# A three-layer graph network on one core: the edge attributes' product moved beside layer A, and the gated layer's normalisations rearranged

### Which function is being tuned?

```python
def _gin_conv(x, src, dst, W1, b1, W2, b2):
    agg = jax.ops.segment_sum(x[src], dst, num_segments=N)
    h = x + agg
    h = jax.nn.relu(h @ W1 + b1)
    return h @ W2 + b2
...
def _L1_gnn_ref(e, a, src, dst, Ws, bs, Wd, bd, Wa, ba, Wm, bm, W1, b1, W2, b2, gamma, beta):
    gate_logits = e[src] @ Ws + bs + (e[dst] @ Wd + bd) + (a @ Wa + ba)
    msg = jax.nn.sigmoid(gate_logits) * (e[src] @ Wm + bm)
    agg = jax.ops.segment_sum(msg, dst, num_segments=e.shape[0])
    h = jax.nn.silu(jnp.concatenate([e, agg], axis=-1) @ W1 + b1)
    upd = h @ W2 + b2
    x = e + upd
    mu = jnp.mean(x, axis=-1, keepdims=True)
    var = jnp.mean((x - mu) ** 2, axis=-1, keepdims=True)
    return (x - mu) * jax.lax.rsqrt(var + LN_EPS) * gamma + beta
edge_index = jnp.stack([src, dst])
x = _layernorm(x + relu(_gin_conv(relu(_gin_conv(x, A's weights)), B's weights)))
x = _layernorm(x + _L1_gnn_ref(x, edge_attr_128, src, dst, ...))
```

### Which lines change?

Layer A: x is handed over in a second form, features first (`node_tiles`), and VectorE adds it to the sums while it copies them out of PSUM, where TensorE had added it by transposes. In every second step of A, TensorE multiplies one edge tile's attributes by Wa, ScalarE copies the product out of PSUM, and it is stored in DRAM (`weighed`). A's second matrix product uses two PSUM banks in turn instead of four. Layer C: the stored product is read back and added to the logits by four transposes instead of the matmul with Wa. ScalarE now does the first normalisation of both groups of a unit, VectorE the multiplication by gamma and the residual of both, one unit later than ScalarE's part; the second normalisation is done two units later than before. Selection matrices have four buffers, and both of a unit are built in the unit before it. The read-back of messages is issued before the load of node rows.

```diff
@@ -120,6 +120,12 @@
     return np.ascontiguousarray(tiles.reshape(TILES * D, TILE))
 
 
+def node_tiles(x):
+
+    tiles = np.stack([x[group_base(g):group_base(g) + GROUP].reshape(P, J, D).transpose(2, 1, 0) for g in range(GROUPS)])
+    return np.ascontiguousarray(tiles.reshape(GROUPS * D, GROUP))
+
+
 def pair_constants():
 
...
@@ -239,19 +246,20 @@
         index = [sb(f"index{u}", [P, 2, J], I32) for u in range(SLOTS)]
         tile_index = [sb(f"tile_index{u}", [P, 2, J], I32) for u in range(UNITS)]
         src_idx, dst_idx = ([i[:, c, :] for i in index] for c in range(2))
-        sel = [sb(f"sel{s}", [P, J, P]) for s in range(2)]
+        sel = [sb(f"sel{s}", [P, J, P]) for s in range(SLOTS)]
         hT = [sb(f"hT{s}", [P, J, P]) for s in range(2)]
         hid = [sb(f"hid{s}", [P, J, P]) for s in range(2)]
 
-        ysum = sb("ysum", [P, BODY, J, D])
+
+        ysum = sb("ysum", [P, SLOTS + BODY, J, D])
         y, y2 = ysum[:, 0:SLOTS], ysum[:, SLOTS:]
-        norm1 = sb("norm1", [P, SLOTS, J, D])
         srcT = sb("srcT", [P, J, P])
         dstT = sb("dstT", [P, J, P])
         attT = [sb(f"attT{u}", [P, J, P]) for u in range(UNITS)]
         gate = sb("gate", [P, J, P])
         half_msg = sb("half_msg", [P, J, P])
         msgT = sb("msgT", [P, J, P])
+        weighed_rows = [srcT, dstT, gate, half_msg]
         msg = sb("msg", [ROWS, D])
         aggT = sb("aggT", [P, J, P])
...
+        A = {**layer_sems("a", GIN + " y"), "x": x, "w1": weights["W1a"], "b1": bias["b1a"], "w2": weights["W2a"], "norm": False, "any": False, "no": 0, "banks": 2, "sels": 2}
         B = {**layer_sems("b", GIN + " y stats chain normed", outs=BODY), "res": slot_sems("b_res", BODY),
-             "x": h1, "w1": weights["W1b"], "b1": bias["b1b"], "w2": weights["W2b"], "b2": brow_bf["b2b"], "norm": True, "any": False, "no": 1}
...
-
+             "msgs": slot_sems("c_msgs", UNITS), "blocks": slot_sems("c_blocks"), "stored": slot_sems("c_stored"), "x": x1, "any": False, "no": 2, "sels": SLOTS}
+
+
+        T = {"stored": slot_sems("t_stored", UNITS), **sems("t", "product copied")}
+        TILES_IN = [len(range(s, TILES, UNITS)) for s in range(UNITS)]
         A_any, B_any, C_any = ({**L, "any": True} for L in (A, B, C))
         G = sems("any", "filled zero turn index wide across same again repeats keep rows att summed old new scattered")
...
@@ -346,6 +357,10 @@
 
         def member(pair, i):
             return (pair[0], 2 * pair[1] + i)
+
+        def weighed_at(r, u, L):
+
+            return (r, u // 2) if L["no"] == 0 and not L["any"] and u % 2 == 1 else None
 
         def run_units(eng, step, lead, lag, begin=0):
...
 
             def edge_sums(L):
                 if L["no"] == 2:
-                    v.memset(norm1[0:ROWS, 0, 0, :], 0.0).then_inc(G["zero"], 1)
+                    v.memset(y2[0:ROWS, 0, 0, :], 0.0).then_inc(G["zero"], 1)
                 with dve.Fori(0, ROW) as t:
                     n = tile_no(L, t)
...
@@ -656,13 +672,17 @@
                     if not L["norm"]:
                         if now := group_at(r, u, 0):
                             dve.wait_ge(L["agg"], upto(*now))
-                            v.tensor_copy(hT[u % 2][:], by_j(banks[u % 2])).then_inc(L["hT"], 1)
+                            if L["any"]:
+                                v.tensor_copy(hT[u % 2][:], by_j(banks[u % 2])).then_inc(L["hT"], 1)
+                            else:
+                                dve.wait_ge(L["in"][u], 16 * (now[0] + 1))
+                                v.tensor_tensor(hT[u % 2][:], by_j(banks[u % 2]), xin[u][:], ALU.add).then_inc(L["hT"], 1)
                         stage_index(group_at(r, u, -SLOTS), L)
                         build(group_at(r, u, -2), L)
                         if last := group_at(r, u, 3):
                             lr, lu = last
                             dve.wait_ge(L["mm2"], upto(lr, lu))
-                            v.tensor_tensor(xres[lu][:], by_j(banks[4 + lu % SLOTS]), b2a[:].to_broadcast([P, J, D]), ALU.add).then_inc(L["y"], 1)
+                            v.tensor_tensor(xres[lu][:], by_j(banks[4 + lu % L["banks"]]), b2a[:].to_broadcast([P, J, D]), ALU.add).then_inc(L["y"], 1)
                         return
 
...
@@ -701,10 +721,8 @@
 
             def step_c(C, r, u):
                 tile, pair, last, after = unit_at(r, u, -AHEAD), unit_at(r, u, 0), unit_at(r, u, 1), unit_at(r, u, -1)
-                chain = last or unit_at(r, u, 2)
-                no = unit_number(r, u)
+                scaled, old, gone = unit_at(r, u, 2), unit_at(r, u, 3), unit_at(r, u, 5)
                 mine, other = LN[u % 2], LN[(u + 1) % 2]
-                gone = unit_at(r, u, 3)
 
                 def first_sum(g, stats):
                     s = g[1] % SLOTS
@@ -713,49 +731,45 @@
                     dve.wait_ge(C["y"], upto(*g))
                     row_stats(y[:, s], stats, C["stats"])
 
+                def second_stats(i):
+                    if scaled:
+                        g = member(scaled, i)
+                        dve.wait_ge(C["y2"], upto(*g))
+                        row_stats(y2[:, g[1]], other["stats"][:, 1, i], C["stats2"])
+
                 waits = []
                 if last:
                     first_sum(member(last, 1), mine["stats"][:, 0, 1])
                     waits.append(("stats", upto(*member(last, 1))))
-                if old := unit_at(r, u, 2):
+                if old:
                     waits.append(("stats2", upto(*member(old, 1))))
-                scales = Scales(mine if chain else None, no, C, 2 * PAIR, waits, off=J)
-                if pair:
-                    build(member(pair, 1), C, scales.go)
-                moments = mine["stats"][:].rearrange("p n g t (e s) -> p (n g t e) s", s=3)
-                if last:
-
-                    a, b = member(last, 0), member(last, 1)
-                    sa, sb_ = a[1] % SLOTS, b[1] % SLOTS
-                    for j in range(J):
+                if gone:
+                    waits.append(("out", upto(*member(gone, 1))))
+                scales = Scales(mine if last or old else None, unit_number(r, u), C, 2 * PAIR, waits)
+                scales.go()
+                if pair and after:
+                    for i in range(2):
+                        build(member(after, i), C, scales.go)
                         scales.go()
-                        ins = v.scalar_tensor_tensor(norm1[:, sa, j, :], y[:, sa, j, :], moments[:, j:j + 1, 1], gamma[:, 0, :], ALU.subtract, ALU.mult)
-                    ins.then_inc(C["w"], 1)
+                if scaled:
+                    for i in range(2):
+                        g = member(scaled, i)
+                        dve.wait_ge(C["normed"], upto(*g))
+                        v.tensor_tensor(y2[:, g[1]], y2[:, g[1]], gamma[:].to_broadcast([P, J, D]), ALU.mult).then_inc(C["wb"], 1)
+                        scales.go()
+                        dve.wait_ge(C["wb"], upto(*g))
+                        v.tensor_tensor(y2[:, g[1]], y2[:, g[1]], xin[g[1]][:], ALU.add).then_inc(C["y2"], 1)
+                        scales.go()
+                scales.go()
+                second_stats(0)
                 scales.end()
-                if last:
-                    if gone:
-                        dve.wait_ge(C["out"], upto(*member(gone, 1)))
-                    dve.wait_ge(C["chain"], no * LINKS)
-                    dve.wait_ge(C["w"], unit_upto(*last))
-                    for j in range(J):
-                        ins = v.scalar_tensor_tensor(y2[:, sa, j, :], norm1[:, sa, j, :], mine["rstd"][:, j:j + 1], xin[a[1]][:, j, :], ALU.mult, ALU.add)
-                    ins.then_inc(C["y2"], 1)
-                    dve.wait_ge(C["normed"], unit_upto(*last))
-                    v.tensor_tensor(norm1[:, sb_], norm1[:, sb_], gamma[:].to_broadcast([P, J, D]), ALU.mult).then_inc(C["wb"], 1)
-                    dve.wait_ge(C["y2"], upto(*a))
-                    row_stats(y2[:, sa], other["stats"][:, 1, 0], C["stats2"])
-                    dve.wait_ge(C["wb"], unit_upto(*last))
-                    v.tensor_tensor(y2[:, sb_], norm1[:, sb_], xin[b[1]][:], ALU.add).then_inc(C["y2"], 1)
-                    dve.wait_ge(C["y2"], upto(*b))
-                    row_stats(y2[:, sb_], other["stats"][:, 1, 1], C["stats2"])
                 if tile and not C["any"]:
                     dve.wait_ge(C["half"], unit_upto(*tile))
                     v.scalar_tensor_tensor(msgT[:], gate[:], 1.0, half_msg[:], ALU.add, ALU.mult).then_inc(C["msgT"], 1)
                     stage_tile(unit_at(r, u, -STAGED), C)
+                second_stats(1)
                 if pair:
                     first_sum(member(pair, 0), other["stats"][:, 0, 0])
-                    if after:
-                        build(member(after, 0), C)
 
             def layers(A, B, C):
                 if A["any"]:
@@ -773,7 +787,7 @@
                 layer_ended(B, lambda: begin_c(C))
```

(155 more changed lines are left out.)

5 lines of the change are left out of this document (2 added, 3 removed).

### What did one profiled run look like?

One profiled execution on the slowest core, in us unless ns is written; L12 is line 12 of the kernel. 1 busy time (PEld: TensorE's weight loads), 2 busy tenths in 40 slices (PEclk: granted clock), 3 DMA queues, 4 the chain that ended last, 5 costly groups with the idle time before them and its releaser, 6 DMA issues.

```text
span 1440.6 us, 31260 instructions
## 1 busy us (share of the span) xinstructions
PE 1273.3 (88%) x7565; PEld 990.9 (69%) x7565; DVE 1144.1 (79%) x4247; ACT 859.7 (60%) x1815; POOL 925.7 (64%) x958
## 2 busy tenths in 40 slices
PE   1599999999879999999993999999999999999983
PEld 0487777777758877777772577777677777767762
DVE  5366656556539999999993499999999999999996
ACT  0133333333317777777774577777777777777765
POOL 5577777777577777777767776666666666666200
PEclk9999999999979999999996999999999999999996
DMA  5466666666467888888864666665666666666531
GB/s 79 131 203 212 201 203 208 201 206 202 155 224 234 283 270 267 275 264 282 267 213 135 201 189 200 200 188 190 201 196 193 195 196 188 192 197 197 167 122 57
DMA packets 198248, 287.47 MB, mean 200 GB/s; under 512 B 46090, under 2 KB 82768, under 8 KB 198198
## 3 DMA queue, kind: packets, MB, share of 16 engines
q1 hardware_dynamic: 155190, 224.36, 46.4%
q0 software_dynamic: 30400, 62.37, 17.7%
q10 hardware_dynamic: 12608, 0.20, 0.6%
HBM read 197.20 MB, written 89.60 MB: 199 GB/s over the span
## 4 chain that ended last, share of the span: by engine, by line
DVE 32%; PE 31%; issue 13%; DMA 11%; ACT 6%; POOL 6%; DVEq 1%; POOLq 0%; ACTq 0%; SPq 0%
PE bank L841 9%; DVE stats L557 7%; PE bank L849 6%; PE bank L860 6%; POOL xsrc L1090 5%; DMA xsrc<-in_x,index 5%; ACT norm L1041 5%; DMA xsrc<-h,index 4%; PE bank L844 4%; DVE ysum L712 3%; DVE sel L550 3%; PE bank L937 2%; DVE ysum L748 2%; DVE rstd L598 2%; DVE msgT L753 2%
## 5 line engine op out<-in xcount | busy, mean ns | idle before, releaser
L1090 POOL DMA_INDIRECT xsrc<-h,index x270 | 267.5, 991 | 95.0 <-issue 68.3
L976 ACT ACTIVATE outt<-ysum,off,rstd 128x128 f32<-128x128 f32 x784 | 322.8, 489 | 5.4 <-DVE off L592 5.4
L1090 POOL DMA_INDIRECT xsrc<-in_x,index x270 | 257.1, 952 | 94.2 <-issue 69.5
L550 DVE TENSOR_SCALAR sel<-consts,dst_local 128x188 f32<-128x188 f32 (+6 forms) x1026 | 284.7, 316 | 0.4 <-issue 0.3
L1090 POOL DMA_INDIRECT esrc<-x,tile_index x196 | 187.9, 959 | 150.9 <-DVE tile_index L541 97.7
L841 PE MATMUL bank<-sel,xsrc 128*128 128x188 f32 (+6 forms) x1368 | 228.7, 307 | 58.7 <-DMA xsrc<-in_x,index 34.6
L841 PEld LDWEIGHTS bank<-sel,xsrc 128*128 128x128 f32 x1368 | 207.1, 193 | 68.9 <-issue 58.3
L1090 POOL DMA_INDIRECT edst<-x,tile_index x196 | 194.8, 994 | 64.4 <-issue 59.1
L557 DVE BATCH_NORM_STATS2 stats<-ysum 128x6 f32<-128x256 f32 x588 | 222.6, 420 | 5.0
L991 ACT ACTIVATE hid<-bank,col_b1a 128x512 f32<-128x512 f32 x98 | 67.3, 687 | 229.9 <-PE bank L849 229.9
L659 DVE COPY hT<-bank 128x512 f32<-128x512 f32 x98 | 67.8, 691 | 138.1 <-PE bank L844 138.1
(11 more groups left out here) (133 smaller groups left out, 2422.5 us busy)
## 6 DMA issues: line engine op xcount, KB each, us to landing
xin<-in_x SPq DMA_DIRECT2D x98, 256.0 KB, 3.5
xin<-h SPq DMA_DIRECT2D x98, 256.0 KB, 3.6
xres<-in_x SPq DMA_DIRECT2D x98, 256.0 KB, 4.1
xin<-x SPq DMA_DIRECT2D x98, 256.0 KB, 3.4
h<-outt SPq DMA_DIRECT2D x97, 256.0 KB
x<-outt SPq DMA_DIRECT2D x97, 256.0 KB
out_dram<-outt SPq DMA_DIRECT2D x97, 256.0 KB, 2.1
xsrc<-msgs SPq DMA_DIRECT2D x270, 64.0 KB
```

The source lines that it names most:

```text
L550: last = v.tensor_scalar(sel[u % 2][:, :, r0:r1], local_node[:, :, q0:q0 + r1 - r0], goes_to, None, ALU.is_equal)
L976: last = a.activation(outt[u % L["outs"]][:, j, :], value[:, j, :], ACT.Identity, bias=ln["off"][:, c:c + 1], scale=ln["rstd"][:, c:c + 1])
L1090: g.indirect_dma_start(dest, None, rows, bass.IndirectOffsetOnAxis(ap=index, axis=0)).then_inc(done, 16)
```

### How fast was the old version?

| | us |
|---|---|
| median of 3 runs (1440.62 to 1443.36) | 1441.43 |
| the profiled execution | 1442.39 |
| its span in the trace | 1440.6 |
| TensorE matmul busy | 1273.3 (88%) |
| TensorE weight load busy | 990.9 (69%) |
| VectorE busy | 1144.1 (79%) |
| GpSimd busy | 925.7 (64%) |
| ScalarE busy | 859.7 (60%) |

### What was expected?

The prediction took TensorE to bound layer C and GpSimd's gathers layer A, with layer B untouched. From 1441 us, -22 in C, +3 in A and +3 at the end gave 1425 us, between 1405 and 1444.

### Faster or slower?

Change in run time: -2.9%.

The changed kernel takes 1399.25 us (median of 4 runs, 1397.96 to 1400.26) against 1441.03 us before (1439.43 to 1443.36): a ratio of 0.9708, 95% interval 0.9692 to 0.9725. That is 42 us less, where the prediction had 16.

The account below looks back on a forecast made before the run.

Parts of the forecast that it names:

- "TensorE sets the pace" of layer C: Gated layer C: TensorE, busy 154.6 of 160 us, was taken to set the 12.5 us unit.
- The product on TensorE, 0.42 us a unit less: Layer C: the Wa product (1.02 us a unit) becomes four transposes (0.60 us), 0.42 us less on the path.
- Half of the wait for msgT goes: Layer C: with VectorE relieved and normalisations waited for later, half of TensorE's 0.44 us wait a unit should go.
- Six microseconds kept back because ScalarE becomes nearly full: Layer C: of -28 us over 46 units only -22 was counted, as ScalarE rises from 9.6 to 11.2 us a unit.
- The end, +3 us: End of the span: two more units of lag were to cost some +3 us.
- Layer A, +3 us: Layer A: added loads and stores make gathers land later, estimated at +3 us over 98 groups.
- whatever TensorE saves: Layer A: GpSimd's gathers, 3.46 us a group, were claimed to pace it regardless of TensorE's savings.
- The way to the other side: Layer A's gathers slow by 0.25 us a group (+24 us), layer C gains only 10 us: 1458 us; slower 0.14.

### Why was the prediction wrong?

Measured 1399.25 us; predicted 1425, with a range down to 1405. The direction was right, though the term that carried two thirds of the forecast gain in layer C, the product taken from TensorE, turned out to be worth 1 us by itself; the gain was 42 us and not 16.

**Main cause.** Layer C was not paced by TensorE but by VectorE's side. Once a unit VectorE writes msgT, the gated messages that TensorE multiplies next, and from the residual sum of a unit's second group to the end of msgT VectorE needed 10.22 us (with 0.45 us of wait for ScalarE's normalisation in it). From there to the next such sum it is 2.36 us, by TensorE (message product, then second layer) and by VectorE's own remaining work alike: together 12.58 us, a unit. Nothing in this is shortened by taking other work from TensorE.

The rearranged normalisations cut VectorE's stretch to 8.32 us; with 2.79 us for the way back through TensorE, measured where it binds, the loop is an estimated 11.1 us, under TensorE's own work, and only then did TensorE set the pace, 11.62 us.

The number that shows it: with the product with Wa moved beside layer A and nothing else, TensorE had 0.42 us less work in each unit and the kernel took 1441.03 us against 1441.96, its wait for msgT grown from 0.44 to 0.86 us a unit. The normalisations alone gave 1415.25 us, both together 1399.25; and three spare whole passes of VectorE put ahead of msgT in each unit of the changed kernel gave 1450.67. What stays open is which of the two ways back held the kernel before: VectorE waited for TensorE there for only 0.02 us a unit, so its own order, with its short idle stretches, was as long as the loop.

- *"TensorE sets the pace" of layer C.* This is the step that failed. It was read from busy shares (96.6% against 93% and 77%), and a small repeated wait of 0.44 us a unit was taken for a trifle beside it. That wait was the sign that TensorE had slack in every unit, and so that nothing taken from TensorE alone would be gained. VectorE at 93% was in fact full: its idle time was one wait for ScalarE and short stretches between dependent instructions. The Trainium skill, Perfetto Trace Analysis, Identifying the Most-Contended Engine, says to optimise the engine with the highest occupancy first, but to judge TensorE's headroom by its share of peak arithmetic and by the busy share of its weight loads, not by the busy share of its matmuls. By weight loads the trace agrees with it: TensorE stands at 70% (112.5 of 160 us) and VectorE, at 93%, comes first, and the normalisations alone gave 27 us where the product alone gave 1. The Trainium skill, Perfetto Trace Analysis, Optimization Strategy, says to find the gaps on the engine looked at and what they wait for; the trace agrees here too: the gap named msgT.
- *The product on TensorE, 0.42 us a unit less.* Right as work (135.2 to 130.5 us of busy time in the 140 us from 1060 us on), worth 1 us alone, and 16 us behind the other half.
- *Half of the wait for msgT goes.* Mis-sized: all of it went, 0.44 us, and a unit fell by 1.02 us where 0.6 was forecast. The wait also stood in TensorE's busy time: from start to start (idle time left out) the transposes ahead of it took 0.16 us less once it was gone and the message product behind it 0.10 less. The sum is 0.42 + 0.44 + 0.26, less 0.09 us by which the transposes of the gathered edge rows took longer. 48 units make that about 48 us between the first msgT and the last (594.5 to 546.8 us from its start to the last one's start), where the forecast had 28 for 46 units.
- *Six microseconds kept back because ScalarE becomes nearly full.* Not needed. ScalarE is 96% busy, yet VectorE takes its results a unit later and does not wait for them, and in 350 us of C only TensorE's weight loads waited for ScalarE, 1.7 and 0.4 us.
- *The end, +3 us.* From the last second-group residual sum to the end of the span it takes 22.9 us and not 17.8: +5.1.
- *Layer A, +3 us.* It was +0.6 (393.7 to 394.3). That TensorE's work there stays level was right. That the gathers pace A "whatever TensorE saves" holds in that direction only: with x added by transposes again and the product kept, A grew by 17 us and TensorE was busy 160 of 160 us. Slower gathers under the added traffic did not show: GpSimd took 951 ns to issue one against 953, and TensorE waited for them 8.9 us in 160 against 10.8, though the loads of x landed after 4.5 us and not 3.4.
- *The way to the other side, gathers slowed by 0.25 us a group and ScalarE late for the next unit (1458 us),* did not occur: the gathers were not slower, and layer C gained 42 us.

### What carries over to other kernels?

When two or three engines are each over 90% busy in a stage, look at who waits before adding up an engine's work. Follow the chain of waits until it comes back to the same instruction, and compare the period with three things: each engine's work, the loop's length, and each engine's own order with the idle stretches between its dependent instructions. The longest is the pace; work taken from the busiest engine turns into its idle time while another is longer, and pays once it is not. Where two are equal, as here, both have to shrink. Add up by starts, not by busy times, where instructions overlap.

### What did the runs show of the hardware that was not expected?

The DMA share of layer A rose from 0.65 to 0.87 (199 to 274 GB/s), and GpSimd took 953 and then 951 ns to issue an indirect gather, with about the same wait of TensorE for them (10.8 us before, 8.9 after, in 160 us). The plain loads of x, 256 KB each, landed after 3.4 us before and 4.5 after, and nobody waited for them.

ScalarE, 96% busy and working in a fixed order through a dozen kinds of work, left TensorE's weight loads waiting for only 2.1 us in 350.

A wait of TensorE costs more than the idle time in its row. In the kernel before, the transposes ahead of the wait for msgT were busy until 0.60 us after their start (1105.53 to 1106.13), where the same unit's other transposes, with no wait behind them, let the next instructions start after 0.44 us (1111.23 to 1111.67); and the eight matmuls behind the wait took 0.99 us from start to start (1106.51 to 1107.50), where they took 0.89 in the kernel after (1103.01 to 1103.90). With the 0.44 us of idle time that is about 0.70 us a unit.
